# Which units of a state-space scan GpSimd takes, and the shape of the tile that it fills

## The chip, the cores and the metric

The kernel runs on one core of a Trainium2 chip. Five engines work side by side and meet at semaphores: PE (TensorE, matmul), DVE (VectorE), ACT (ScalarE), POOL (GpSimd) and SP (SyncE, which here issues all transfers). The metric is the time of one execution on the device in microseconds (us); lower is better.

## The reference, cut to what matters

Four layers follow each other, each `x = x + layer(groupnorm(x))` on an image of 8 x 64 x 64 x 96. Each layer projects x to 2 x 192 channels, convolves one half (3 x 3, or causal with 3 taps), and runs selective scans over its 4096 positions: in four directions in layers 0, 1 and 2, in one in layer 3. The scan is where the time goes:

```python
def step(h, inp):
    u_t, d_t, b_t, c_t = inp
    dA = jnp.exp(d_t[..., None] * A[None])
    h = dA * h + (d_t * u_t)[..., None] * b_t[:, :, None, :]
    y = jnp.einsum('bkdn,bkn->bkd', h, c_t)
    return (h, y)
```

There are 192 channels (d) and 16 states (n) for each channel. After the scans the directions are added up, normalised, gated and projected back.

## The kernel before

Each layer has three stages, one after the other: `expand_stage` (norm, projection, convolution), `scan_stage` (this case) and `merge_stage` (adding the directions, norm, gate, projection).

In `scan_stage` positions are cut into chunks of 1024 (CH), and batches are taken in pairs, so that the 2 x 192 channels fill three tiles of 128 partitions (TILES). A chunk has 3 x 16 = 48 steps (STEPS), one for each tile and state; a step is one recurrence over 128 partitions and 1024 positions. Two steps make a unit: 8 units a tile (TILE_UNITS), 24 a chunk (UNITS). The body of the hardware loop has two chunks, 48 units (BU), and all four layers together run it 104 times (64 chunks in each of layers 0 to 2, 16 in layer 3).

For a step the engines do this:

- ACT makes the decay, exp(delta * A), from `delta4` (line 1102).
- The product du * B, which is fed into the recurrence, is made in one of two ways. If DVE does it, PE spreads B over the partitions into a PSUM tile `slot` (`fill_b`, line 899), and DVE multiplies `slot` by `du4` in place (`multiply`, line 1037); the decay then lies in one of three `decay` tiles. If the unit is POOL's (`on_pool`), SP loads the row of B into `b4` with four DMAs, and POOL multiplies it with `du4` for both steps of the unit at once into `made` (line 1284); there is no fill, and ACT writes the decay into the free `slot`.
- DVE scans: line 1063 reads `decay` and `slot`, line 1059 reads `slot` (the decay) and `made`. Both write `h`, a ring of four units (H_RING), each of two rows of CH + 1.
- POOL multiplies both steps' h by C in place (`gate`, line 1263), PE folds the result and adds it up over the states in `psy` (`reduce`, line 969), and ACT copies the sum of a tile to `ybuf` (line 1179).
- ACT copies the last column of h to `state` (line 1110).

Every engine has its order written out for the 48 units of a body. DVE takes the steps in turn. PE fills two steps ahead (FILL_LAG) and reduces unit v - 2 after the second step of unit v (REDUCE_LAG); the fill of a step waits until DVE has finished the scan that used this `slot`, two steps before. POOL multiplies for unit v + 2 (POOL_LEAD) before it gates unit v. ACT makes decays two steps ahead (AHEAD); where the decay goes to `slot`, it is issued last in its step, after the other work of ACT. Into these orders the preparation of the next tile is woven, at fixed steps of the 16 of a tile: projection of delta on PE in steps 0 and 1, `relu` and absolute value on ACT in step 2, exponential in 3, logarithm and the copy of `ybuf` in 4, correction in 5, the sum on PE in 4 to 7, the copy to `delta` on ACT in 8. In unit 4 of a tile POOL makes `du` (line 1276), and SP spreads `delta` (from unit 3 on) and `du` (from unit 4 on, and the second pair in unit 7) over the partitions, 8 DMAs for a pair of groups (line 778), into rings of three and two. In the last four units of each 12 SP also loads C for four units on. SP loads B for two POOL units ahead once the gate of the present one is done; its queue is in order, so each wait in it holds back all behind it.

The diff touches the choice of POOL's units and the tile `made`, a ring of two, which had rows of CH + 1 of which the first column is not used.

Of the kernel before, what the change touches and what calls it, by code (L numbers as in the profile page):

```python
# [24 lines left out]
P = 128  # L25
# [10 lines left out]
CH = 1024  # L36
# [18 lines left out]
TILE_UNITS = UNITS // TILES  # L55
# [1 line left out]
BATCH_UNITS = UNITS // 2  # L57


POOL_UNITS, POOL_LEAD = (2, 5, 7), 2  # L60
H_RING, DECAY_RING, DELTA_RING, DU_RING, B_RING, MADE_RING = 4, 3, 3, 2, 2, 2
AHEAD, FILL_LAG, REDUCE_LAG = 2, 2, 2
FLAT = 2 * NS * CH // P
# [534 lines left out]
def scan_stage(nc, kind, T, W, useq, neg_a, yseq, bcdram, splitdram):  # L598
# [18 lines left out]
    BU = BODY_CHUNKS * UNITS  # L617
    BODY_PAIRS = BODY_CHUNKS * PAIRS_OF_GROUPS


    on_pool = [v for v in range(BU) if v % TILE_UNITS in POOL_UNITS]
    PB = len(on_pool)
    assert PB % B_RING == 0 and PB % MADE_RING == 0 and BU % H_RING == 0 and BODY_PAIRS % DELTA_RING == 0 and BODY_PAIRS % DU_RING == 0

    def place(s):

        return s // STEPS, s // NS % TILES, s % NS

    def by_vector(s):

        return s + 1 - sum((2 * v <= s) + (2 * v + 1 <= s) for v in on_pool)

    def pair_of(v):

        return v // QUADS
# [4 lines left out]
    def c_count(v):  # L640

        return 64 * (v // BATCH_UNITS + 1)

    def b_count(k):

        return 64 * (k // B_RING + 1)
# [5 lines left out]
    def du_count(j):  # L652

        return 128 * (j // DU_RING + 1)
# [12 lines left out]
    with ExitStack() as ctx:  # L667
        sem = stage_semaphores(nc, ctx, names)
        def sb(name, shape, dt=F32):
            return ctx.enter_context(nc.sbuf_tensor(name + W["tag"], shape, dt))  # L670

        def ring(name, n, shape=(P, CH), dt=F32):
            return [sb(f"{name}{j}", list(shape), dt) for j in range(n)]
# [12 lines left out]
        delta4, du4 = ring("delta4_", DELTA_RING, (P, 2, CH)), ring("du4_", DU_RING, (P, 2, CH))  # L686
# [2 lines left out]

        h = ring("h", H_RING, (P, 2, CH + 1))  # L690
        c4, b4 = ring("c4_", QUADS), ring("b4_", B_RING)

        made = ring("made", MADE_RING, (P, 2, CH + 1))
        c_in = [sem[f"c_in{j}"] for j in range(QUADS)]
        b_in = [sem[f"b_in{j}"] for j in range(B_RING)]
        delta_in = [sem[f"delta_in{j}"] for j in range(DELTA_RING)]
# [2 lines left out]
        slot = [ctx.enter_context(nc.psum_tensor(f"slot{j}" + W["tag"], [P, CH], F32)) for j in range(2)]  # L699
# [9 lines left out]
        def backward(q):  # L709
            return both_ways and q % 2 == 1  # L710
# [9 lines left out]
        with nc.Block() as block:  # L720
# [304 lines left out]
            @block.vector  # L1025
            def _(dve):
                def multiply(C0, body, s):

                    q, t, n = place(s)
                    count = by_vector(s)  # L1030
                    dve.wait_ge(sem["b_full"], body * by_vector(BS - 1) + count)
                    j = pair_of(s // 2)
                    if s // 2 % QUADS == 0 or s // 2 % QUADS == 1 and s // 2 - 1 in on_pool and s % 2 == 0:
                        dve.wait_ge(du_in[j % DU_RING], body * DU_BODY + du_count(j))


                    dve.tensor_tensor(slot[s % 2][:], du4[j % DU_RING][:, s % 2, :], slot[s % 2][:], ALU.mult)\  # L1037
                        .then_inc(sem["b_multiplied"], 1)

                def scan(C0, body, s, g):  # L1040
                    q, t, n = place(s)
                    S = C0 * STEPS
                    dve.wait_ge(sem["decay_ready"], S + (s + 1))
                    v = s // 2
                    if s % 2 == 0:

                        dve.wait_ge(sem["reduced"], C0 * UNITS + (v + 1 + REDUCE_LAG))

                        dve.wait_ge(sem["state_saved"], C0 * UNITS + (v + 1))
                    if s == 0:  # L1050
                        dve.wait_ge(sem["state_zeroed"], g + 1)
                    k = s % STEPS
                    order = slice(None, None, -1) if backward(q) else slice(None)
                    first = state[:, q if both_ways else 0, k:k + 1]
                    out = h[v % H_RING][:, s % 2, 1:]
                    if v in on_pool:
                        p = on_pool.index(v)
                        dve.wait_ge(sem["pool_multiplied"], body * PB + (p + 1))
                        dve.tensor_tensor_scan(out, slot[s % 2][:, order], made[p % MADE_RING][:, s % 2, 1:][:, order],  # L1059
                                               first, ALU.mult, ALU.add).then_inc(sem["h_ready"], 1)  # L1060
                    else:
                        dve.wait_ge(sem["b_multiplied"], body * by_vector(BS - 1) + by_vector(s))
                        dve.tensor_tensor_scan(out, decay[s % DECAY_RING][:, order], slot[s % 2][:, order],  # L1063
                                               first, ALU.mult, ALU.add).then_inc(sem["h_ready"], 1)


                dve.sem_inc(sem["h_ready"], H_START)
                for j in range(H_RING):
                    dve.memset(h[j][:], 0.0).then_inc(sem["zeroed"], 1)
                per_g = (2 if both_ways else 1) * NCH // BODY_CHUNKS  # L1070
                with dve.Fori(0, G) as g:
                    with dve.Fori(0, per_g) as half:
                        body = g * per_g + half
                        C0 = body * BODY_CHUNKS
                        for s in range(BS):
                            q, t, n = place(s)
                            if s // 2 not in on_pool:
                                multiply(C0, body, s)
                            scan(C0, body, s, g)
# [172 lines left out]
            @block.gpsimd  # L1252
            def _(pool):
                def gate(C0, body, v):


                    pool.wait_ge(sem["h_ready"], C0 * STEPS + (2 * v + 2 + H_START))
                    g = v % QUADS
                    if v % BATCH_UNITS < QUADS:
                        pool.wait_ge(c_in[g], body * C_BODY + c_count(v))  # L1260
                    both = h[v % H_RING]
                    order = slice(None, None, -1) if backward(v // UNITS) else slice(None)
                    pool.tensor_tensor(both[:, :, 0:CH], both[:, :, 1:],  # L1263
                                       c4[g][:, order].unsqueeze(1).broadcast_to((P, 2, CH)), ALU.mult)\
                        .then_inc(sem["gated"], 1)

                def delta_u(i, T_):

                    q, t = T_ // TILES % BODY_CHUNKS, T_ % TILES
                    pool.wait_ge(sem["delta_ready"], i * BODY_TILES + (T_ + 1))  # L1270
                    pool.wait_ge(sem["x_full"], i * (64 * BODY_CHUNKS) + 64 * (T_ // TILES + 1))
                    if T_:

                        for j in (2 * T_ - 2, 2 * T_ - 1):
                            pool.wait_ge(du_in[j % DU_RING], i * DU_BODY + du_count(j))
                    pool.tensor_tensor(du[:], delta[:], u[q][:, t, :], ALU.mult).then_inc(sem["du_ready"], 1)  # L1276

                def multiply(i, v):

                    k = on_pool.index(v % BU) + PB * (v // BU)  # L1280
                    j = pair_of(v)
                    pool.wait_ge(b_in[k % B_RING], i * B_BODY + b_count(k))
                    pool.wait_ge(du_in[j % DU_RING], i * DU_BODY + du_count(j))
                    pool.tensor_tensor(made[k % MADE_RING][:, :, 1:], du4[j % DU_RING][:],  # L1284
                                       b4[k % B_RING][:].unsqueeze(1).broadcast_to((P, 2, CH)), ALU.mult)\
                        .then_inc(sem["pool_multiplied"], 1)

                pool.sem_inc(sem["gated"], REDUCE_LAG)
                delta_u(0, 0)
                with pool.Fori(0, NC // BODY_CHUNKS) as i:  # L1290
                    C0 = i * BODY_CHUNKS
                    for v in range(BU):
                        if v % TILE_UNITS == DU_AT:
                            delta_u(i, v // TILE_UNITS + 1)
                        if v + POOL_LEAD in on_pool:
                            multiply(i, v + POOL_LEAD)
                        gate(C0, i, v)
# [381 lines left out]
def build(nc, args, out, layers=(0, 1, 2, 3)):  # L1679
# [12 lines left out]
    with ExitStack() as ctx:  # L1692
# [25 lines left out]
        for n in layers:  # L1718
            kind = KINDS[n]
            count = SEQS[kind] * PAIRS * NCH  # L1720
            results = DIRS[kind] * PAIRS * NCH
            expand_stage(nc, kind, T, W[n], x_t, useq[0:count], zgate)
            scan_stage(nc, kind, T, W[n], useq[0:count], neg_a[n], yseq[0:results], bcdram, splitdram)
            merge_stage(nc, kind, T, W[n], useq[0:count], yseq[0:results], zgate, x_t, out, n == layers[-1])
# [110 lines left out]
```

## Time and profile before

| | |
|---|---|
| median of 3 runs | 36579.1 us (36576.5 to 36594.8) |
| the profiled execution | 36576.5 us, span 36573.2 us |
| DVE, POOL, PE, ACT busy | 91%, 87%, 74%, 52% of the span |
| mean granted clock of TensorE | 0.812 |
| multiplies by B on POOL | 1872, 18 in each of 104 bodies |
| multiplies by B on DVE | 6240, two for a unit, 30 units in each body |

The span is the time from the first to the last instruction on the core; the time of the execution holds some 3 us more. The busy share is an average over stages with different limits, so it says which engines are candidates, and the waits and the order of starts within a stage say which of them sets the pace. In a row of instructions the first time is the start from the beginning of the span, the second the duration, and what stands in square brackets is the idle time of the engine before it with the instruction that ended it.

### The profile page before, as it was taken

The numbers are of one execution on the slowest core, as the hardware profiler recorded it, in microseconds if no ns is written. First come the engines' busy times: TensorE is split into PE (matmuls) and PEld (weight loads), VectorE is DVE, ScalarE is ACT, GpSimd is POOL, SyncE is SP. The second block draws the span as 40 slices with busy tenths as digits, with TensorE's granted clock in tenths as the row PEclk, the third lists the DMA queues.
The fourth block names the chain that finished last, engine by engine and source line by source line (L and its number), as shares of the span: only waits on it lengthen the run. The fifth ranks groups of instructions, "written<-read, shape, count | busy, mean of one in ns | idle before, by whom it ended". The sixth has DMA issues, their size and how long they took to land. (4 is left out here: it accounts for less than half of the span.)

```text
span 36573.2 us, 335475 instructions
## 1 busy us (share of the span) xinstructions
PE 26993.5 (74%) x76784; PEld 7534.8 (21%) x76784; DVE 33321.1 (91%) x18007; ACT 18984.1 (52%) x23286; POOL 31958.8 (87%) x7984
## 2 busy tenths in 40 slices
PE   5777777777766777777777766777777777766777
PEld 2111111111222111111111112111111111112114
DVE  6999999999977999999999977999999999976993
ACT  4555555555534555555555534555555555534551
POOL 1999999999962999999999961999999999974994
PEclk7888888888878888888888878888888888877885
DMA  4666666666675666666666675666666666675665
GB/s 154 171 174 172 175 173 172 173 171 173 173 237 175 172 173 173 172 173 172 172 171 172 173 234 172 173 172 172 174 174 172 173 173 172 171 240 183 173 173 177
DMA packets 2428243, 6486.09 MB, mean 177 GB/s; under 512 B 704848, under 2 KB 849616, under 8 KB 2416336
## 3 DMA queue, kind: packets, MB, share of 16 engines
q1 hardware_dynamic: 2426576, 6471.86, 65.8%
q14 instruction: 1597, 13.08, 0.1%
q8 instruction: 70, 1.15, 0.0%
HBM read 3070.92 MB, written 764.47 MB: 105 GB/s over the span
## 5 line engine op out<-in xcount | busy, mean ns | idle before, releaser
L1263 POOL TENSOR_TENSOR h<-h,c 128x2048 f32<-128x2048 f32 x4992 | 20757.7, 4181 | 96.0 <-DVE h L1063 56.7
L1063 DVE TENSOR_TENSOR_SCAN h<-decay,state,slot 128x1024 f32<-128x1024 f32 x6240 | 14647.6, 2347 | 832.1 <-issue 37.9
L969 PE MATMUL psy<-h,t_fold 128*32 128x512 f32 x40000 | 11425.2, 749 | 0.8 <-POOL h L1263 0.8
L899 PE MATMUL slot<-bc,pick 96*128 96x512 bf16 x12496 | 4653.8, 461 | 7470.6 <-DVE h L1059 5824.4
L1284 POOL TENSOR_TENSOR made<-du,b 128x2048 f32<-128x2048 f32 x1872 | 8481.4, 4531 | 605.9 <-DMA b<-bcdram 605.9
L1059 DVE TENSOR_TENSOR_SCAN h<-slot,state,made 128x1024 f32<-128x1024 f32 x3744 | 8568.5, 2327 | 19.1 <-ACT slot L1102 15.5
L1102 ACT ACTIVATE decay<-delta,na 128x1024 f32<-128x1024 f32 x6248 | 7067.9, 1145 | 1700.8 <-DVE h L1063 1501.2
L1037 DVE TENSOR_TENSOR slot<-du,slot 128x1024 f32<-128x1024 f32 x6240 | 7535.2, 1208 | 310.8 <-PE slot L899 270.7
L1102 ACT ACTIVATE slot<-delta,na 128x1024 f32<-128x1024 f32 x3744 | 4175.7, 1115 | 4172.7 <-DVE h L1063 4166.0
L969 PEld LDWEIGHTS psy<-h,t_fold 128*32 128x32 f32 x40000 | 2310.5, 130 | 8297.4 <-issue 7987.9
L1276 POOL TENSOR_TENSOR du<-delta,u 128x1024 f32<-128x1024 f32 x628 | 1479.2, 2355 | 2356.6 <-ACT delta L1156 2356.6
L899 PEld LDWEIGHTS slot<-bc,pick 96*128 96x128 bf16 x12496 | 778.3, 102 | 13211.3 <-DVE h L1059 8924.8
L1110 ACT COPY state<-h 128x2 f32<-128x2 f32 x4992 | 923.7, 185 | 3947.4 <-DVE h L1063 2985.4
L917 PE MATMUL psc<-dts,wdt 32*128 32x512 f32 x2512 | 1971.0, 874 | 0.9 <-ACT dts L1190 0.9
L1654 POOL TENSOR_TENSOR ya<-ya,yb 128x1024 f32<-128x1024 f32 x360 | 999.9, 2786 | 849.0 <-DMA ub<-useq 777.0
L907 PE MATMUL psc<-u,wx 128*96 128x512 f32 x2544 | 1586.3, 742 | 52.7 <-DMA bdt<-in_bdt 52.1
L1125 ACT ACTIVATE relu<-psc,bdt 128x1024 f32<-128x1024 f32 x628 | 700.4, 1115 | 1601.1 <-PE psc L917 1601.1
L1156 ACT COPY delta<-psc 128x1024 f32<-128x1024 f32 x628 | 636.1, 1013 | 1424.0 <-PE psc L936 1424.0
L1598 DVE SCALAR_TENSOR_TENSOR total<-ub,dsum,ya 128x1024 f32<-128x1024 f32 x240 | 461.0, 1927 | 906.5 <-DMA ub<-useq 518.2
L936 PE MATMUL psc<-log,t_ident 128*128 128x512 f32 x2512 | 1219.7, 608 | 8.9
L936 PE MATMUL psc<-relu,t_ident 128*128 128x512 f32 x2512 | 1213.1, 606 | 9.2 <-ACT ex L1126 9.2
L936 PE MATMUL psc<-excess,t_less 128*128 128x512 f32 x2512 | 1181.9, 592 | 0.0
(111 smaller groups left out, 19215.1 us busy)
## 6 DMA issues: line engine op xcount, KB each, us to landing
delta<-delta SPq DMA_DIRECT2D x10048, 128.0 KB, 2.5
du<-du SPq DMA_DIRECT2D x10048, 128.0 KB, 2.9
b<-bcdram SPq DMA_DIRECT2D x7520, 128.0 KB, 2.8
c<-bcdram SPq DMA_DIRECT2D x6720, 128.0 KB, 2.8
u<-useq SPq DMA_DIRECT2D x212, 1536.0 KB, 6.7
yseq<-ybuf SPq DMA_DIRECT2D x624, 512.0 KB, 2.9
ya<-yseq SPq DMA_DIRECT2D x420, 512.0 KB, 4.4
yb<-yseq SPq DMA_DIRECT2D x360, 512.0 KB, 5.2
```

Source lines behind the costliest of these rows:

```text
L899: mm = pe.matmul(slot[s % 2][:, cols], pick[:, rows_of, :], bc[q % 2][:, cols], start=True, stop=True)
L907: mm = pe.matmul(psc[0:96, HALF[a]], wx[q][:, s, :], u[q][:, s, HALF[a]], start=(s == 0), stop=(s == TILES - 1))
L917: pe.matmul(psc[:, HALF[a]], wdt[q][:, t, :], dts[q][:, HALF[a]], start=True, stop=True)\
L936: mm = pe.matmul(psc[:, HALF[a]], T["less" if term == 2 else "ident"][:, :], (relu, log, excess, ex)[term][:, HALF[a]], start=(term == 0), ...
L969: mm = pe.matmul(psy[rows, cols], T["fold"][:, :], h[v % H_RING][:, c, cols], start=(v % QUADS == 0), stop=(v % QUADS == QUADS - 1), skip_ ...
L1037: dve.tensor_tensor(slot[s % 2][:], du4[j % DU_RING][:, s % 2, :], slot[s % 2][:], ALU.mult)\
L1059: dve.tensor_tensor_scan(out, slot[s % 2][:, order], made[p % MADE_RING][:, s % 2, 1:][:, order], first, ALU.mult, ALU.add).then_inc(sem[" ...
L1063: dve.tensor_tensor_scan(out, decay[s % DECAY_RING][:, order], slot[s % 2][:, order], first, ALU.mult, ALU.add).then_inc(sem["h_ready"], 1)
L1102: act.activation(dst[:], delta4[j % DELTA_RING][:, s % 2, :], ACT.Exp, scale=na[q][:, k:k + 1])\
L1263: pool.tensor_tensor(both[:, :, 0:CH], both[:, :, 1:], c4[g][:, order].unsqueeze(1).broadcast_to((P, 2, CH)), ALU.mult)\
L1276: pool.tensor_tensor(du[:], delta[:], u[q][:, t, :], ALU.mult).then_inc(sem["du_ready"], 1)
L1284: pool.tensor_tensor(made[k % MADE_RING][:, :, 1:], du4[j % DU_RING][:], b4[k % B_RING][:].unsqueeze(1).broadcast_to((P, 2, CH)), ALU.mult)\
```

## The change

```diff
-POOL_UNITS, POOL_LEAD = (2, 5, 7), 2
+POOL_EVERY, POOL_LEAD = 3, 2
...
-    on_pool = [v for v in range(BU) if v % TILE_UNITS in POOL_UNITS]
+    on_pool = [v for v in range(BU) if v % POOL_EVERY == POOL_EVERY - 1]
...
-
-        made = ring("made", MADE_RING, (P, 2, CH + 1))
+        made = ring("made", MADE_RING, (P, 2, CH))
...
                     if v in on_pool:
                         p = on_pool.index(v)
                         dve.wait_ge(sem["pool_multiplied"], body * PB + (p + 1))
-                        dve.tensor_tensor_scan(out, slot[s % 2][:, order], made[p % MADE_RING][:, s % 2, 1:][:, order],
+                        dve.tensor_tensor_scan(out, slot[s % 2][:, order], made[p % MADE_RING][:, s % 2, order],
                                                first, ALU.mult, ALU.add).then_inc(sem["h_ready"], 1)
...
-                    pool.tensor_tensor(made[k % MADE_RING][:, :, 1:], du4[j % DU_RING][:],
+                    pool.tensor_tensor(made[k % MADE_RING][:], du4[j % DU_RING][:],
                                        b4[k % B_RING][:].unsqueeze(1).broadcast_to((P, 2, CH)), ALU.mult)\
                         .then_inc(sem["pool_multiplied"], 1)
```

Before, POOL multiplies for units 2, 5 and 7 of each tile of 8. After, it does so for each third unit of the body: 2, 5, 8, 11, ..., 47. The period of three doesn't divide the 8 units of a tile, so the places in a tile differ: 2 and 5 in the first tile of a chunk, 0, 3 and 6 in the second, 1, 4 and 7 in the third. The ring `made` loses the unused first column of each row and is read and written from element 0 on. All orders that ask whether a unit is in `on_pool` (fills, multiplies, decays, loads of B) follow the new list.

## Rows read from the trace of the kernel before

**Rows 1.** The page, head and part 1: busy time of each engine.

```profile
span 36573.2 us, 335475 instructions
...
PE 26993.5 (74%) x76784; PEld 7534.8 (21%) x76784; DVE 33321.1 (91%) x18007; ACT 18984.1 (52%) x23286; POOL 31958.8 (87%) x7984
```

**Rows 2.** The page, part 5, groups: count, busy us, mean ns, idle before.

```profile
L1263 POOL TENSOR_TENSOR h<-h,c 128x2048 f32<-128x2048 f32 x4992 | 20757.7, 4181 | 96.0 <-DVE h L1063 56.7
...
L1284 POOL TENSOR_TENSOR made<-du,b 128x2048 f32<-128x2048 f32 x1872 | 8481.4, 4531 | 605.9 <-DMA b<-bcdram 605.9
```

**Rows 3.** Groups of DVE from 4000 to 6000 us, inside a scan stage.

```profile
L1063 DVE TENSOR_TENSOR_SCAN h<-decay,state,slot 128x1024 f32<-128x1024 f32 x403 | 946.0, 2347 | 51.5 <-ACT state L1207 4.2
L1059 DVE TENSOR_TENSOR_SCAN h<-slot,state,made 128x1024 f32<-128x1024 f32 x242 | 553.8, 2327 | 1.1 <-ACT slot L1102 1.0
L1037 DVE TENSOR_TENSOR slot<-du,slot 128x1024 f32<-128x1024 f32 x403 | 486.7, 1208 | 5.1 <-issue 2.7 <-PE slot L899 2.3
```

**Rows 4.** Groups of POOL in the same 2000 us.

```profile
L1263 POOL TENSOR_TENSOR h<-h,c 128x2048 f32<-128x2048 f32 x322 | 1339.5, 4184 | 2.9 <-DVE h L1059 2.0 <-DVE h L1063 0.4
L1284 POOL TENSOR_TENSOR made<-du,b 128x2048 f32<-128x2048 f32 x122 | 553.0, 4533 | 29.8 <-DMA b<-bcdram 29.8
L1276 POOL TENSOR_TENSOR du<-delta,u 128x1024 f32<-128x1024 f32 x41 | 96.7, 2358 | 0.0
```

**Rows 5.** Waits of DVE, whole execution: us in total, times, longest us.

```profile
DVE slot L1037 <- PE slot L899: 270.7, 32, 64.2
...
DVE h L1063 <- ACT state L1207: 31.6, 17, 2.2
DVE h L1063 <- ACT decay L1102: 21.8, 34, 1.6
```

**Rows 6.** DVE in order of time: start us, duration us, instruction.

```profile
5042.54 1.21 DVE L1037 TENSOR_TENSOR slot<-du,slot 128x1024 f32<-128x1024 f32 x1
5043.88 2.35 DVE L1063 TENSOR_TENSOR_SCAN h<-decay,state,slot 128x1024 f32<-128x1024 f32 x1
5046.15 1.21 DVE L1037 TENSOR_TENSOR slot<-du,slot 128x1024 f32<-128x1024 f32 x1
5047.46 2.35 DVE L1063 TENSOR_TENSOR_SCAN h<-decay,state,slot 128x1024 f32<-128x1024 f32 x1
5049.72 4.57 DVE L1059 TENSOR_TENSOR_SCAN h<-slot,state,made 128x1024 f32<-128x1024 f32 x2
5054.20 1.21 DVE L1037 TENSOR_TENSOR slot<-du,slot 128x1024 f32<-128x1024 f32 x1
```

**Rows 7.** Line 1059, 4000 to 6000 us: duration ns min/median/max, first and last start.

```profile
L1059 DVE TENSOR_TENSOR_SCAN h<-slot,state,made x242: 2322/2325/2352, 4006.9 to 5995.5; 128x1024 f32<-128x1024 f32 x121
```

**Rows 8.** PE in order of time, around unit 1 of a tile.

```profile
4967.58 3.62 PE L969 MATMUL psy<-h,t_fold 128*32 128x512 f32 x8
...
5023.79 1.03 PE L899 MATMUL slot<-bc,pick 96*128 96x512 bf16 x2 [1.92 <-DVE h L1063]
5024.76 2.07 PE L917 MATMUL psc<-dts,wdt 32*128 32x512 f32 x2
5026.76 6.46 PE L969 MATMUL psy<-h,t_fold 128*32 128x512 f32 x16
5033.21 0.60 PE L899 MATMUL slot<-bc,pick 96*128 96x512 bf16 x2
```

**Rows 9.** ACT in order of time, step 4 of a tile and a later decay.

```profile
5034.14 0.99 ACT L1179 COPY ybuf<-psy 128x1024 f32<-128x1024 f32 x1
5035.03 1.05 ACT L1139 ACTIVATE log<-ex 128x1024 f32<-128x1024 f32 x1
...
5046.27 1.12 ACT L1102 ACTIVATE slot<-delta,na 128x1024 f32<-128x1024 f32 x1 [0.21 <-DVE h L1063]
```

**Rows 10.** SP in order of time: one spread of `du`.

```profile
5002.46 4.94 SPq L778 DMA_DIRECT2D du<-du  x8
```

**Rows 11.** The page, part 6: count, KB each, us from issue to landing.

```profile
du<-du SPq DMA_DIRECT2D x10048, 128.0 KB, 2.9
```

## Prediction

> **What bounds the kernel now.** I read the page first, for the engines [rows 1]: DVE is busy 91% of the span, POOL 87%, PE 74%, so two engines are candidates, and averages over all stages cannot choose between them. The costliest groups [rows 2] all lie in `scan_stage`. POOL's 4992 gates and 1872 multiplies by B show the size of the loop: one body of the loop is 48 units, so 4992 / 48 = 104 bodies, and 1872 / 104 = 18 POOL units in each.
>
> Then I took one stretch from the middle of a scan stage, 4000 to 6000 us, and asked each of the two engines for its groups. DVE [rows 3]: 946.0 + 553.8 + 486.7 = 1986.5 us busy. POOL [rows 4]: 1339.5 + 553.0 + 96.7 = 1989.2 us. Both look full, and the reader should not stop here: being busy is not the same as setting the pace. What decides is who waits for whom. POOL waits 29.8 us for its B loads and 2.4 us for h. DVE's idle time is 51.5 us before the 403 scans that follow a multiply, 0.128 us each, and only 4.2 us of it has a late releaser; it is the handover from the multiply to the scan of the same step, not a wait that another engine could shorten. Before the other two forms it idles 6.2 us. Over the whole execution, the waits of DVE inside the scan stage [rows 5] are 270.7 us in only 32 instances for a `slot` filled by PE (the longest 64.2 us, so these are beginnings of stages), 31.6 us for the zeroed state and 21.8 us for a decay. There is no row in which DVE waits for POOL's `h` or waits long for `made`.
>
> So DVE paces the scan stages, and POOL, though almost as full, follows behind it. The check is DVE's own sequence [rows 6]. Starts, not durations, give the cost, as neighbouring instructions overlap by 0.09 us. A unit that DVE does alone (multiply, scan, multiply, scan) runs from 5042.54 to 5049.72: 7.18 us. A unit whose product POOL made (two scans) runs from 5049.72 to 5054.20: 4.48 us. The 2000 us hold 403 / 2 = 201.5 of the first and 121 of the second: 201.5 x 7.18 + 121 x 4.48 = 1989 us. Only 11 us in 2000 are unexplained, so DVE's own instructions are the time.
>
> **The change, part by part.**
>
> *The choice of units.* Before, units 2, 5 and 7 of each 8 are POOL's, 18 of 48. After, each v with v % 3 == 2: 2, 5, 8, ..., 47, which is 16 of 48. Two units a body go from POOL to DVE, 2 x 104 = 208 in all.
>
> On DVE each of them costs 7.18 - 4.48 = 2.70 us more: 208 x 2.70 = 562 us. Bounds: the durations alone, 2 x 1.208 + 2 x (2.347 - 2.327) = 2.46 us [rows 3], give 511 us; with the 0.128 us before each scan, 2.71 us and 564 us. I take the starts, 562 us, since they hold overlap and handover both. Nothing hides this: DVE is the engine that sets the time.
>
> On POOL 208 multiplies of 4.533 us each fall away [rows 4], 943 us. Per body POOL then has 48 x 4.184 + 16 x 4.533 + 6 x 2.358 = 287 us against DVE's 32 x 7.18 + 16 x 4.48 = 301 us. Before it was 296 us against 296 us. I cost this gain at nothing: it becomes idle time of POOL. The 8 loads of B per body that fall away (four for each POOL unit) and POOL's waits for B [rows 4] lie behind the same cover.
>
> On PE and ACT: two more units a body are filled by PE (1.03 us a step or less [rows 8]) and two fewer receive their decay in `slot` instead of a decay buffer. Both have slack on average (74% and 52% busy [rows 1]).
>
> *The new places.* The old places were the same in every tile of 8 units. The new ones are units 2, 5 in the first tile, 0, 3, 6 in the second, 1, 4, 7 in the third. PE, ACT and SP follow orders written for the tile, so I walked through what stands queued there.
>
> PE, second tile. After the second multiply of unit 1 can be filled, PE has in its queue: the fill, half of the delta projection, one reduction, and only then the fill of unit 2, which DVE needs 7.18 us after the end of unit 0. Before, unit 2 was POOL's and needed no fill. The rows at the same place of the tile [rows 8]: fill from 5023.79, projection from 5024.76, two reductions in 6.46 us from 5026.76. Half of that is 3.23, so one reduction would end at 5029.99, and a fill of 0.60 to 1.03 us [rows 8] ends at 5030.6 to 5031.0, against 5023.79 + 7.1 = 5030.9 when DVE wants it. A single reduction that is wholly at the slower rate takes 3.62 us [rows 8], which makes it 5031.0 to 5031.4. Stall: nothing to 0.5 us, on 208 tiles, so 0 to 104 us. New in PE's favour, the projection's first half comes earlier there. I take 0.12 us a tile, 25 us.
>
> ACT, second tile. Unit 3 is now POOL's, so its decay goes to `slot`, and ACT issues it last in the step, behind the copy of `ybuf` and the logarithm: 0.99 + 1.05 + 1.12 = 3.16 us [rows 9]. The copy waits for the next reduction, which now stands behind a fill that needs the end of unit 1. With 0.60 to 1.03 us for the fill and 6.46 - 3.62 = 2.84 to 3.62 us for the reduction [rows 8] the decay is ready 6.6 to 7.8 us after unit 1 ends, and DVE wants it after 7.18 us. Bounds: 0 to 0.6 us on 208 tiles, 0 to 130 us. I take nothing, since 6.46 us for two reductions is less than 2 x 3.62: the quicker rate has begun by then.
>
> SP. On unit 20 SP now issues a B load between the C load and the spread of `du`. A pair's spread is 8 DMAs and takes 4.94 us to issue [rows 10], 0.62 us each, so the 4 + 4 DMAs of the two loads take 4.9 us too; a DMA lands 2.9 us after its issue [rows 11]. On POOL gate 19 starts when unit 19 ends, 4.48 us before unit 20's end; 4.18 + 2.36 + 4.18 us later gate 20 is done, at 6.2 us. `du` has then landed at 6.2 + 4.9 + 4.9 - 0.6 + 2.9 = 18.3 us (the last DMA's issue begins 0.6 us before the spread ends), and DVE reaches unit 24 at 7.18 + 7.18 + 4.48 = 18.8 us: in time by 0.5 us. Counted from the end of its issue it would be late by 0.1 us, and I bound it by 0 to 0.3 us, 0 to 62 us; I take nothing. Unit 8, which POOL now multiplies, needs `du` 2 gates (8.4 us) after POOL made it, and spread and landing take 7.2 to 7.8 us; if it is late, POOL waits, and DVE wants the product only after units 6 and 7, 14.4 us.
>
> *The shape of `made`.* Rows of CH instead of CH + 1, written and read from offset 0. Before, half 0 started at element 1 and half 1 at element 1026, so one odd and one even. If an odd start cost DVE anything, the two scans of a POOL unit would differ. They don't: the 242 scans that read it lie between 2322 and 2352 ns with the median at 2325 [rows 7], and a pair of them takes 4.57 us, 2 x 2.33 less the overlap [rows 6]. The scan that reads no `made`, from aligned buffers, is slower, not faster, 2347 ns [rows 3]. So on DVE: nothing, bounds 0 and -20 ns x 3328 = -67 us. On POOL the write may move from 4.53 us towards the gate's 4.18 us or stay; either is idle time of POOL.
>
> Here a rule of the Trainium skill speaks against me. Vector Engine (DVE) Microarchitecture Reference, section on fixed cost and the SBUF access granule: a port streams at its full rate only from pairs of words that start on an 8-byte boundary, and pairs on an odd word took 1.30 instead of 1.054 ns a column there. Read so that it bites on half 0 of `made`, it would give 1024 x 0.25 ns = 0.25 us for each of 1664 scans, an estimate of 416 us back, and a sum of 36,750 instead of 37,160. The min and median above don't show such a step in this kernel.
>
> **Sum.** The profiled execution took 36576.5 us beside its span of 36573.2 us, and lies 2.7 us below the median of the runs, 36579.1. 36576.5 + 562 (DVE's added multiplies) + 25 (PE late in the second tile) + 0 (ACT, SP, POOL, `made`) = 37,163; I say 37,160 us, 1.6% longer.
>
> **Rivals.**
>
> *New waits on top (15%).* The three places add up: PE 0.5, ACT 0.6, SP 0.3 us on 208 tiles each is 291 us, so up to 37,430. If only one of them bites in full it is 37,200 to 37,270. For it: the margins worked out above are all below 1 us. Against it: POOL and SP get lighter, and at the old places PE has made DVE wait only 32 times [rows 5].
>
> *The reads of `made` get faster (4%), the one that ends at no change or faster.* Place: the scan of line 1059. It decides from 562 / 3328 = 0.17 us a scan on, or 0.34 us on each scan of half 0. At that it gives 36,576; with 0.2 us on each scan 36,470. Against it: both halves take the same now, and 2325 ns of a scan that is not slowed by its other operand leaves little to gain.
>
> *POOL sets the pace (2%).* For it: 1989 of 2000 us busy. It would give 9.1 us a body back: 36,576 - 943 = 35,630. Against it: DVE would have to be waiting for `reduced` or `made`, and it waits 10 us in 2000. At the most DVE's own sum remains, which is longer than before.
>
> *The added work is partly covered (7%).* The spacing of three units everywhere is more even, and the waits for the state and a decay, 31.6 + 21.8 = 53 us [rows 5], may vanish: 37,139 - 50 = 37,080 to 37,110.
>
> **How the numbers follow.** My forecast, 37,120 to 37,240, has 72%. Its own bounds are the 511 us and the first 100 us of waits. The range, 37,060 to 37,380, takes in the covered case and a good half of the case of new waits. A measurement of this kernel tells 0.2% (73 us) from no change. Slower by more than that: 72 + 15 + 7 = 94%, and about 1% from an alignment that gives less than it must. Same 3%, faster 2%.
>
> **What the changed profile should show.** Line 1037: 6240 + 416 = 6656 multiplies of 1.21 us; line 1059: 3328 scans, still near 2325 ns, and this alone refutes the rival on `made` if so; line 1284: 1664. In 2000 us of a scan stage DVE still about 1985 us busy, and POOL down from 1989 to about 1905 us, waiting for DVE's h. Each scan stage longer by 562 / 104 x 32 = 173 us, the expand and merge stages as before. New waits, if they come: line 1037 for PE in unit 2 and line 1059 for ACT in unit 3 of the second tile. I would be wrong if POOL's missing load let DVE's own instructions get shorter, which no row of before lets me see, as POOL is never idle there.

## The result, and the profile after

The changed kernel takes 37438.7 us (median of 4 runs, 37430.3 to 37442.2) against 36583.7 us: ratio 1.0233, 95% interval 1.0216 to 1.0251. It is 855 us slower, where the forecast had added 587 us (562 + 25); the time lies 59 us above the range of the forecast. The profiled execution's span grew from 36573.2 to 37434.6 us, 861 us.

The page of the changed kernel, head, part 1 and the groups of the scan stage (lines after 692 have moved up by one):

```profile
span 37434.6 us, 335995 instructions
...
PE 27489.6 (73%) x77616; PEld 7503.9 (20%) x77616; DVE 33867.2 (90%) x18423; ACT 19017.1 (51%) x23286; POOL 31107.2 (83%) x7776
...
L1262 POOL TENSOR_TENSOR h<-h,c 128x2048 f32<-128x2048 f32 x4992 | 20800.0, 4176 | 2260.4 <-DVE h L1062 1988.6
L1062 DVE TENSOR_TENSOR_SCAN h<-decay,state,slot 128x1024 f32<-128x1024 f32 x6656 | 15625.1, 2348 | 814.5 <-ACT state L1206 33.2
...
L1036 DVE TENSOR_TENSOR slot<-du,slot 128x1024 f32<-128x1024 f32 x6656 | 8048.1, 1209 | 675.1 <-PE slot L898 569.1
...
L1283 POOL TENSOR_TENSOR made<-du,b 128x2048 f32<-128x2048 f32 x1664 | 7531.6, 4526 | 151.3 <-DMA b<-bcdram 121.9
L1058 DVE TENSOR_TENSOR_SCAN h<-slot,state,made 128x1024 f32<-128x1024 f32 x3328 | 7609.3, 2327 | 4.6 <-ACT slot L1101 4.5
```

Beside [rows 2 to 4] the reader sees that the counts are as worked out (6656, 3328, 1664) and that none of DVE's three instructions in the scan stage changed its duration: the multiply took 1.209 us, the two scans 2.348 and 2.327 us. POOL has become the engine that waits, 2260 us ahead of its gates where it waited 96 us before. What was not forecast stands in the idle time ahead of line 1036: 675 us, of which 569 us are for PE's fill of `slot`; before it was 311 and 271 us.

The waits of DVE in the scan stage, whole execution, after (us in total, times, longest us), to lay beside [rows 5]:

```profile
DVE slot L1036 <- PE slot L898: 569.1, 303, 63.2
...
DVE slot L1036 <- issue: 103.0, 81, 3.6
```

The wait for PE rose from 270.7 us in 32 instances to 569.1 us in 303. Assigned to steps by the multiply's place in its body, the idle time ahead of step 20 and step 68 (unit 2 of each second tile) adds up to 158 us, that ahead of 36 and 84 (unit 2 of each third tile) to 162 us, in 299 instances; the other 249 us are four starts of stages, as before. There was no multiply at these steps before, as POOL made the product. A multiply that needs no wait starts 0.08 us ahead of the end of the scan before it, so one that waits is late by its idle time and this overlap. Counted so, as lateness, it is 174 us in the second tile and 173 us in the third. All figures for single steps below are lateness. Here is a wait of the first kind, DVE and then PE, in order of time (start us, duration us):

```profile
1769.35 4.57 DVE L1058 TENSOR_TENSOR_SCAN h<-slot,state,made 128x1024 f32<-128x1024 f32 x2
1773.84 1.20 DVE L1036 TENSOR_TENSOR slot<-du,slot 128x1024 f32<-128x1024 f32 x1
...
1778.75 2.35 DVE L1062 TENSOR_TENSOR_SCAN h<-decay,state,slot 128x1024 f32<-128x1024 f32 x1
1781.91 1.23 DVE L1036 TENSOR_TENSOR slot<-du,slot 128x1024 f32<-128x1024 f32 x1 [0.82 <-PE slot L898]
```

```profile
1771.74 1.03 PE L898 MATMUL slot<-bc,pick 96*128 96x512 bf16 x2 [3.24 <-DVE h L1058]
1772.70 2.07 PE L916 MATMUL psc<-dts,wdt 32*128 32x512 f32 x2
1774.70 1.03 PE L898 MATMUL slot<-bc,pick 96*128 96x512 bf16 x2
...
1777.67 3.63 PE L968 MATMUL psy<-h,t_fold 128*32 128x512 f32 x8
1781.23 1.07 PE L898 MATMUL slot<-bc,pick 96*128 96x512 bf16 x4
```

Unit 0 of the second tile is now POOL's. PE has no fill for it and stands idle for 3.24 us until DVE's first scan of the unit frees a `slot`. Then come a fill, half of the projection, a fill, the other half, a reduction, all at the slow rate, and the fill for unit 2 begins at 1781.23, 7.3 us after DVE finished unit 0 at 1773.9; DVE wanted its result at 1781.0, and its multiply starts only at 1781.9, when the first two of these four matmuls are done. In the third tile unit 1 is POOL's, and both halves of the projection stand in a row between two reductions; first PE, then DVE:

```profile
2431.72 3.63 PE L968 MATMUL psy<-h,t_fold 128*32 128x512 f32 x8
2435.28 3.78 PE L916 MATMUL psc<-dts,wdt 32*128 32x512 f32 x4
2438.99 3.63 PE L968 MATMUL psy<-h,t_fold 128*32 128x512 f32 x8
2442.55 1.50 PE L898 MATMUL slot<-bc,pick 96*128 96x512 bf16 x4
```

```profile
2443.62 1.23 DVE L1036 TENSOR_TENSOR slot<-du,slot 128x1024 f32<-128x1024 f32 x1 [1.26 <-PE slot L898]
```

The granted clock in just these two stretches of PE (busy us and count of each engine, then PEclk) is 0.50, the 1.2 GHz level, with PE busy all of the time:

```profile
1774.70:1781.20 6.50, 6.50 (x13) 1.18 (x12) 6.16 (x4) 3.92 (x5) 6.50 (x2) 0.50 0.86 211
2430.80:2442.50 11.70, 11.70 (x22) 2.37 (x22) 11.33 (x6) 5.83 (x8) 10.14 (x4) 0.50 0.47 112
```

### The profile page after: what moved, and what is told of

Same layout as the page of the kernel before. It is cut to its first block and busy times, and to the rows that moved or that the text cites. A ratio compares the mean times of both kernels' runs of the same rounds, so it can differ in the third digit from the quotient of the medians.

```text
span 37434.6 us, 335995 instructions
## 1 busy us (share of the span) xinstructions
PE 27489.6 (73%) x77616; PEld 7503.9 (20%) x77616; DVE 33867.2 (90%) x18423; ACT 19017.1 (51%) x23286; POOL 31107.2 (83%) x7776
## 5 line engine op out<-in xcount | busy, mean ns | idle before, releaser
L1062 DVE TENSOR_TENSOR_SCAN h<-decay,state,slot 128x1024 f32<-128x1024 f32 x6656 | 15625.1, 2348 | 814.5 <-ACT state L1206 33.2
L898 PE MATMUL slot<-bc,pick 96*128 96x512 bf16 x13328 | 4969.0, 466 | 7855.6 <-DVE h L1058 4802.3
L1036 DVE TENSOR_TENSOR slot<-du,slot 128x1024 f32<-128x1024 f32 x6656 | 8048.1, 1209 | 675.1 <-PE slot L898 569.1
L1101 ACT ACTIVATE decay<-delta,na 128x1024 f32<-128x1024 f32 x6664 | 7570.4, 1145 | 1817.4 <-DVE h L1062 1640.1
L1283 POOL TENSOR_TENSOR made<-du,b 128x2048 f32<-128x2048 f32 x1664 | 7531.6, 4526 | 151.3 <-DMA b<-bcdram 121.9
L1058 DVE TENSOR_TENSOR_SCAN h<-slot,state,made 128x1024 f32<-128x1024 f32 x3328 | 7609.3, 2327 | 4.6 <-ACT slot L1101 4.5
L1101 ACT ACTIVATE slot<-delta,na 128x1024 f32<-128x1024 f32 x3328 | 3716.7, 1117 | 6373.7 <-DVE h L1062 6367.5
L968 PEld LDWEIGHTS psy<-h,t_fold 128*32 128x32 f32 x40000 | 2165.1, 127 | 7917.9 <-issue 7576.5
L916 PE MATMUL psc<-dts,wdt 32*128 32x512 f32 x2512 | 2171.5, 974 | 0.9 <-ACT dts L1189 0.9
L935 PE MATMUL psc<-ex,t_ident 128*128 128x512 f32 x2512 | 1181.5, 592 | 0.0
```

The source lines that it names most:

```text
L898: mm = pe.matmul(slot[s % 2][:, cols], pick[:, rows_of, :], bc[q % 2][:, cols], start=True, stop=True)
L916: pe.matmul(psc[:, HALF[a]], wdt[q][:, t, :], dts[q][:, HALF[a]], start=True, stop=True)\
L935: mm = pe.matmul(psc[:, HALF[a]], T["less" if term == 2 else "ident"][:, :], (relu, log, excess, ex)[term][:, HALF[a]], start=(term == 0), ...
L968: mm = pe.matmul(psy[rows, cols], T["fold"][:, :], h[v % H_RING][:, c, cols], start=(v % QUADS == 0), stop=(v % QUADS == QUADS - 1), skip_ ...
L1101: act.activation(dst[:], delta4[j % DELTA_RING][:, s % 2, :], ACT.Exp, scale=na[q][:, k:k + 1])\
L1283: pool.tensor_tensor(made[k % MADE_RING][:], du4[j % DU_RING][:], b4[k % B_RING][:].unsqueeze(1).broadcast_to((P, 2, CH)), ALU.mult)\
```

## The experiments

All ratios are to the kernel before, run on the same chip. The kernel before took 36566.8 to 36583.7 us in these sessions, and the changed kernel was timed in one of them only (the one of 36583.7). So where a time below is set against the changed kernel's 37438.7 us, 14 to 17 us of the difference can be the session's.

**made_only: the shape of `made` alone.** The kernel before with the three lines on `made` changed.

```diff
-        made = ring("made", MADE_RING, (P, 2, CH + 1))
+        made = ring("made", MADE_RING, (P, 2, CH))
```

> Only the tile made has its new shape (rows of CH, read and written from element 0); POOL keeps units 2, 5 and 7 of each 8. Theory A (the added DVE work and PE's late fills make the whole difference): no change, ratio 1.000 within 0.002, scans of line 1058/1059 at 2.33 us as before. Rival B (the new shape costs something, on DVE or through POOL): the time moves by part of the 300 us that the count of units leaves open, so 36,650 to 36,900 us.

Measured: 36567.0 us against 36567.4, ratio 1.000 (0.999 to 1.001). The shape costs and gives nothing that 0.1% (37 us) would show; rival B is out, and the 855 us come from the choice of units.

**fewer_old_places: 16 POOL units a body, at old places.**

```diff
-    on_pool = [v for v in range(BU) if v % POOL_EVERY == POOL_EVERY - 1]
+    PLACES = ((2, 5), (2, 5, 7), (2, 5, 7))
+    on_pool = [v for v in range(BU) if v % TILE_UNITS in PLACES[v // TILE_UNITS % TILES]]
```

> 16 POOL units a body as in the changed kernel and the new shape of made, but at old places of a tile: 2 and 5 in the first tile of a chunk, 2, 5 and 7 in the second and the third. Theory A: only the 208 units that DVE now multiplies itself cost time, 208 x 2.68 = 557 us; about 37,140 us, and no new waits of DVE for a slot filled by PE. Rival C (what counts is how many units DVE has, and its price is higher than the starts of before show): the same as the changed kernel, about 37,440 us. Either may be off by up to 75 us in layer 1, where the start of the loop body may or may not wait for code.

Measured: 37138.3 us, ratio 1.0157 (1.0140 to 1.0174), 571 us over before. Its waits of DVE:

```profile
DVE slot L1037 <- PE slot L899: 266.8, 18, 62.8
DVE slot L1037 <- issue: 109.4, 87, 3.3
```

The wait for PE is what it was before the change. So with 16 units at old places the cost is 571 us, and 284 us of the 855 are a matter of places. Rival C is out. The wait named `issue` rose here too, and comes up again below.

**second_tile_new and third_tile_new: new places in one tile of the three.**

```diff
-    PLACES = ((2, 5), (2, 5, 7), (2, 5, 7))
+    PLACES = ((2, 5), (0, 3, 6), (2, 5, 7))
```

> As fewer_old_places, but the second tile of a chunk has the places of the changed kernel (0, 3, 6): 2 and 5, then 0, 3, 6, then 2, 5, 7. Theory A: unit 2 of the second tile now needs a fill that stands in PE's queue behind the projection and a reduction; 208 waits of about 0.84 us, 174 us more than fewer_old_places, about 37,310 us. Rival C: the same time as fewer_old_places.

```diff
-    PLACES = ((2, 5), (2, 5, 7), (2, 5, 7))
+    PLACES = ((2, 5), (2, 5, 7), (1, 4, 7))
```

> As fewer_old_places, but the third tile of a chunk has the places of the changed kernel (1, 4, 7): 2 and 5, then 2, 5, 7, then 1, 4, 7. Theory A: the fill of unit 2 of the third tile is late; 208 tiles with 0.83 us on average, 173 us more than fewer_old_places, about 37,310 us, and together with second_tile_new the two differences add up to that of the changed kernel. Rival C: the same time as fewer_old_places.

Measured: second_tile_new 37227.3 us (ratio 1.0180, 1.0163 to 1.0197), 89 us over fewer_old_places; third_tile_new 37536.2 us (1.0266, 1.0249 to 1.0283), 398 us over it and 97 us over the changed kernel itself. Waits of DVE, the first of each kernel, second_tile_new ahead of third_tile_new:

```profile
DVE slot L1037 <- PE slot L899: 354.9, 131, 62.5
```

```profile
DVE slot L1037 <- PE slot L899: 254.9, 14, 62.8
DVE h L1059 <- POOL made L1284: 228.1, 176, 2.5
DVE slot L1037 <- DMA du<-du: 173.1, 192, 2.4
```

The second tile alone shows the expected wait at steps 20 and 68, but 113 us of it, not 174. For the third tile alone the expectation was missed: PE is late by 4 us only, and two waits that were not expected, 228.1 + 173.1 us, make up the 398. The first is for POOL's product of unit 17 of each chunk. SP loads B two POOL units ahead: here after the gate of unit 13, behind three spreads, and in the changed kernel after the gate of unit 11, ahead of them. SP in third_tile_new and then in the changed kernel, in order of time:

```profile
2418.59 4.97 SPq L778 DMA_DIRECT2D delta<-delta  x8
2423.60 5.16 SPq L778 DMA_DIRECT2D du<-du  x8
2428.80 5.03 SPq L778 DMA_DIRECT2D delta<-delta  x8
2433.94 1.90 SPq L763 DMA_DIRECT2D b<-bcdram  x4
```

```profile
2410.70 1.81 SPq L762 DMA_DIRECT2D b<-bcdram  x4
2412.62 4.97 SPq L777 DMA_DIRECT2D delta<-delta  x8
```

POOL and DVE of third_tile_new at unit 17, and DVE at unit 24:

```profile
2438.23 4.52 POOL L1284 TENSOR_TENSOR made<-du,b 128x2048 f32<-128x2048 f32 x1 [2.32 <-DMA b<-bcdram]
```

```profile
2442.79 4.59 DVE L1059 TENSOR_TENSOR_SCAN h<-slot,state,made 128x1024 f32<-128x1024 f32 x2 [0.87 <-POOL made L1284]
2485.83 1.23 DVE L1037 TENSOR_TENSOR slot<-du,slot 128x1024 f32<-128x1024 f32 x1 [0.78 <-DMA du<-du]
```

The second wait is for `du` at the first multiply of a chunk: 74.6 us at unit 24, in 102 of 104 bodies, and 98.5 us at unit 0. POOL, held up at unit 17, finishes the gate of unit 20 at 2474.9 there, 6.1 us later than in the changed kernel, while DVE comes to unit 24 only 3.6 us later; and SP spreads `du` for unit 24 after that gate. So the places don't add up tile by tile; what a place costs depends on its neighbours.

**fill_first, its control, and second_tile_order: only PE's order.** In step 1 of a tile the fill of step 4 goes ahead of the reduction.

```diff
-                        fill_b(C0, s + FILL_LAG)
                         q, t, n = place(s)
+                        if n != 2:
+                            fill_b(C0, s + FILL_LAG)
...
+                        if n == 1:
+                            fill_b(C0, s + 1 + FILL_LAG)
```

> The changed kernel with one thing moved in PE's order: in step 1 of each tile the fill of step 4 (unit 2) is issued ahead of the reduction instead of behind it. All work stays. Theory A (the late fill of unit 2 behind projection and reduction is the unforeseen part): the waits of DVE in steps 20, 68, 36 and 84 of a body, 347 us in all, go; about 37,090 us. Rival D (the waits come from PE being too slow as a whole at the lower clock, and only move): at least 37,300 us, with waits at later steps.

> The same move in PE's order, made in the kernel before, where unit 2 is POOL's in every tile and needs no fill, so the order does not change at all. Both theories: ratio 1.000 within 0.002. It is the control for the move.

Measured: fill_first 37337.7 us (1.0209, 1.0192 to 1.0226), 101 us less than the changed kernel (87 if each is taken over its own kernel before) where 347 were expected; the control 36571.0 against 36570.0 us (1.000, 0.9991 to 1.001). Waits of DVE in fill_first:

```profile
DVE h L1065 <- PE psy L968: 258.8, 208, 1.3
DVE slot L1039 <- PE slot L898: 249.5, 4, 62.8
```

All waits for a fill at the four steps are gone. In the third tile a new one stands in their place, exactly once in each of the 208: the reduction behind the fill is late, and DVE's scan of unit 2 waits for the place in the ring `h` that it frees. There rival D was right.

The same edit with `(t, n) != (1, 2)` and `(t, n) == (1, 1)`, so for the second tile only:

> The changed kernel with the fill of step 4 ahead of the reduction of step 1 in the second tile of a chunk alone. Theory A: in the second tile the lateness is a matter of order and goes without a successor, in the third it is a matter of PE's whole time at the lower clock and stays. Waits at steps 20 and 68 gone (174 us), those at 36 and 84 as they were; about 37,265 us. Rival D (a reduction that comes later always costs a wait elsewhere): 37,340 to 37,440 us.

Measured: 37134.0 us (1.0155, 1.0138 to 1.0172), 304 us less than the changed kernel where 174 were expected (288 if each is taken over its own kernel before). That is 567 us over before, no more than fewer_old_places costs with the same number of units. Waits of DVE:

```profile
DVE slot L1039 <- PE slot L898: 274.8, 24, 63.3
```

The third tile's order was left alone, and of its 173 us only 30 remain (28 of them at step 84). What differs there is PE's clock. Counting the projections at the third tile, 62% of their matmuls ran at the slow rate in the changed kernel and 22% in this one; at the second tile 93% and 89%. The page has the mean over all of them, changed kernel first:

```profile
L916 PE MATMUL psc<-dts,wdt 32*128 32x512 f32 x2512 | 2171.5, 974 | 0.9 <-ACT dts L1189 0.9
```

```profile
L916 PE MATMUL psc<-dts,wdt 32*128 32x512 f32 x2512 | 1966.7, 887 | 0.9 <-ACT dts L1192 0.9
```

So most of the third tile's wait came and went with the second's. How the one changed the clock in the other, these runs don't show.

**projection_early.** Both halves of the projection in step 0.

```diff
-                        if n in DELTA_AT:
-                            a = DELTA_AT.index(n)
+                        for a in range(HALVES if n == 0 else 0):
```

> The changed kernel with both halves of the projection of delta in step 0 of a tile on PE. In the second tile the fill of step 3 waits for the end of unit 0, and the projection's second half no longer stands between it and the reduction: 1.0 + 3.6 us and the fill of unit 2 is in time, so the waits at steps 20 and 68 (174 us) go. In the third tile unit 1 has no fill, so both halves follow each other there already: the waits at steps 36 and 84 (173 us) stay. Theory A: about 37,265 us. Rival D: the waits move to other steps and the time stays within 50 us of 37,440.

Measured: 37360.7 us (1.0215, 1.0198 to 1.0232), 78 us less. The waits at steps 20 and 68 fell from 174 to 91 us, where none was expected, those at 36 and 84 from 173 to 137. The expectation forgot that the projections stand behind the fill of step 2, and this waits for DVE's first scan of unit 0, as in the rows above (1771.74): the queue is as long as before, only ordered otherwise. PE of this kernel:

```profile
1771.42 1.03 PE L898 MATMUL slot<-bc,pick 96*128 96x512 bf16 x2 [3.24 <-DVE h L1057]
1772.38 3.78 PE L916 MATMUL psc<-dts,wdt 32*128 32x512 f32 x4
1776.10 1.03 PE L898 MATMUL slot<-bc,pick 96*128 96x512 bf16 x2
1777.06 3.63 PE L968 MATMUL psy<-h,t_fold 128*32 128x512 f32 x8
```

**short_projection.** In the third tile the projection covers 128 columns of each half instead of 512, so three quarters of it are left out.

```diff
-                    pe.matmul(psc[:, HALF[a]], wdt[q][:, t, :], dts[q][:, HALF[a]], start=True, stop=True)\
+                    cols = slice(a * BANK, a * BANK + columns)
+                    pe.matmul(psc[:, cols], wdt[q][:, t, :], dts[q][:, cols], start=True, stop=True)\
...
+                                          columns=BANK // 4 if t == 2 else BANK)
```

> The changed kernel with a part of the computation left out: in the third tile of a chunk each half of the projection of delta covers 128 columns instead of 512. It takes about three quarters of 3.8 us from what stands ahead of the fill of unit 2 there, and nothing from any other engine. Theory A: the waits at steps 36 and 84 (up to 1.3 us each, 173 us) go, those at 20 and 68 stay; about 37,265 us. Rival G (the waits in the third tile come from something else that ends at the same time, as POOL's gates): unchanged, about 37,440 us.

Measured: 37180.7 us (1.0166, 1.0149 to 1.0183), 258 us less. At steps 36 and 84 no wait is left, so it is PE's time ahead of the fill that counts there, and rival G is out. The second tile's waits fell too, to 100 us, which was not expected; here a change in the third tile acted on the second, in a way that the runs don't show either.

**code_moved and order_and_code: the wait that has no releaser.** The changed kernel and five of the others (fewer_old_places, fill_first, second_tile_order, projection_early, short_projection) have a wait of some 2.8 us named `issue` ahead of the first multiply of each body, in one layer only: layer 2 in fewer_old_places, layer 1 in the rest. The kernel before has at most 1.0 us at this place, but 37.9 us of `issue` ahead of the first scan of a body, in 25 bodies of layer 1. One of the 2.8 us in the changed kernel, in order of time:

```profile
13243.00 1.23 DVE L1036 TENSOR_TENSOR slot<-du,slot 128x1024 f32<-128x1024 f32 x1 [2.63 <-issue]
```

The edit stands ahead of the loop of layer 1 alone and moves all DVE code behind it by 16 instructions:

```diff
+                if kind == "snake":
+                    for j in range(16):
+                        dve.memset(pad_tile[:, j:j + 1], 0.0)
```

> The changed kernel with 16 tiny memsets of a tile of its own on DVE ahead of the loop of layer 1 alone (under 2 us in all), which move the place of all later DVE code. Theory E (the 2.8 us at the first multiply of each body of layer 1 are a wait for code): this wait falls to the 0.3 us of the other layers, 75 us less, about 37,365 us, unless a later layer's loop gets it instead. Rival F (it is a wait for data of layer 1's own order): it stays at 2.8 us.

> second_tile_order with the 16 small memsets of code_moved, so both remedies at once. If the two causes are separate the gains add up: about 37,265 - 70 = 37,195 us. If the place of the code is not what matters, or falls badly for another layer, up to 75 us more.

Measured: code_moved 37371.8 us (1.0221, 1.0204 to 1.0238), 67 us less (53 if each is taken over its own kernel before). In layer 1 the lateness of the first multiply fell from 89 to 19 us. The waits for PE at the four steps fell too, from 347 to 306 us, and 14 us came at the first multiply of layer 2 and 13 us at step 20 of layer 1, where all 32 bodies now wait some 0.5 us. Its row answers to the 103.0 us of the changed kernel:

```profile
DVE slot L1037 <- issue: 44.2, 77, 2.5
```

order_and_code: 37099.5 us (1.0144, 1.0127 to 1.0161), 35 us less than second_tile_order, where 70 were expected; layer 1's wait fell from 91 to 22 us, but steps 36 and 84 have 54 us of waits for PE again, 24 more than in second_tile_order. Theory E holds as far as this: 16 instructions outside the loop took the wait away, with data and order inside it unchanged. That it is the fetch of the loop's first instructions fits and was not shown by itself.

No version beats the kernel before. The best of those with 16 POOL units is 533 us over it.

## Why the prediction was wrong

*What bounds the kernel* held. DVE paces the scan stages; its instructions kept their durations, and POOL's relief of 943 us came out as waiting of POOL (2260 us ahead of its gates, 96 before).

*The added multiplies* held: 562 us forecast. The starts over the whole trace of before have medians of 7.18 and 4.48 us a unit, 2.70 us apart, 561 us; fewer_old_places lies 571 us above before, with a wait named `issue` of 75 us in one layer and some 60 us fewer small waits elsewhere.

*`made`* held: nothing on DVE, measured by itself as 1.000. The rule on pairs at an odd word (Vector Engine (DVE) Microarchitecture Reference of the Trainium skill, fixed cost and access granule) would have given 416 us back, an estimate, as I read it for `made`; made_only shows 0 within 0.1%. The scan of line 1059 took 2327 ns with either start.

*PE, second tile*, is the step that failed. I forecast 0.12 us a tile, 25 us; it was 0.84 us, 174 us, above my upper bound of 0.5 us too. Two things in it were wrong. I wrote that the projection's first half comes earlier, in PE's favour; it stands behind a fill that waits for DVE's first scan of unit 0, and as unit 0 is a short POOL unit, PE started the queue that I had added up 0.8 us after the end of unit 0 in the rows above and 0.57 us on average of the 208 tiles, where it was 0.06 us before. This is the larger part. And I priced the reduction with 3.23 us, half of a pair in which the clock had risen. The one reduction that stands ahead of the fill took 3.48 us on average at this place before, and 3.58 us after; the queue from its first fill to DVE's multiply took 7.36 us, where DVE leaves it 7.0. In the rows above PE had just been idle for 3.2 us, and the granted clock was 0.50 through the whole queue. The share of projections at the slow rate at this tile rose from 49% to 93%. That the idle time is what lowered the clock fits, but no run changed it by itself.

*PE, third tile* was left out, a term put at nothing without a reason. I walked the queue of the second tile and not that of the third, where the POOL unit 1 leaves PE only 4.48 us and both halves of the projection follow each other. It was 173 us, as much as the second tile's.

*ACT and SP* held at nothing for the changed kernel: line 1058 waited 4.5 us for ACT, and DVE never waited for `du`. But SP's margin of 0.5 us for `du` at unit 24 was as thin as it looked. In third_tile_new, where POOL had fallen behind DVE, `du` was late there in 102 of 104 bodies, by up to 2.0 us. What made POOL fall behind was B for unit 17, for whose product DVE waited up to 2.5 us; the walk had not looked at this load.

*The sum.* 561 + 298 (waits for PE, 569.1 - 270.7) + 64 (`issue` ahead of the multiply, 103.0 - 39.3) - 88 (the scans' waits for `issue`, a decay and the multiply before them, 92.6 us before and 4.5 after) = 835 of 861 us. Of the other 26 us some 25 are the 0.08 us of overlap that each of the 299 late multiplies loses. The forecast's sum had neither of the last two terms; that they nearly cancel is luck. The case "new waits on top" that I gave 15% is what happened, by the mechanism of PE, which it priced at up to 0.5 us on 208 tiles; it was 0.84 us on 416.

## What to carry to other kernels

When work moves between engines in a loop whose order is written by hand, walk the queue of each helping engine at every place that changes, all phases of the pattern, and price matmuls at the slow rate where the new pattern lets the engine idle ahead of them, not at the rate that they had in the old one. A period that doesn't divide the tile's makes a different schedule of each tile; here the two units a body that went to DVE cost 571 us and their places 284 us, and moving one fill ahead of one reduction, in one tile of three, took the 284 us away. A margin below one slow matmul group (3.6 us) is no margin.

## What the runs showed of the hardware that I had not expected

- Moving code alone took 53 to 67 us off the time. 16 tiny instructions ahead of a loop took a wait of some 2.8 us at each of its bodies away and put one of some 0.5 us at another step of each; the waits for PE changed with it, from 347 to 306 us. Six of the kernels had the long wait, five in layer 1 and one in layer 2; it has no releaser in the profile.
- PE's granted clock in one tile depended on waits in another. Taking 174 us of waits out of the second tile by an order alone also took 143 us out of the third, with the share of slow projections there falling from 62% to 22%.
- DVE's scans and multiply, each with one operand in SBUF and one in PSUM, kept their durations to a nanosecond when POOL went from 87% to 83% busy (2.347 against 2.348 us, 2.327 and 2.327, 1.208 and 1.209).
- PE of the changed kernel was busy without a gap from 2430.80 to 2442.50 us, with two reductions and a whole projection, and the granted clock was 0.50 in all of it.
